# Scores in portions between the turning products, and two small thresholds as two-tensor operations

## The edit

TensorE's order in the loop body is changed. The three chunks of tile 0's scores now stand before the first, second and third group of four turning products; of tile 1's scores two chunks stand before the context product and one behind it. The waits that stood in front of each group of matmuls are kept, as functions of their own. Two small VectorE operations with a constant (negating two values for each row, comparing the counts with the right count) become operations of two tensors, with the constants set once by GpSimd.

```diff
@@ -1745,6 +1745,8 @@
         rc = k.sb(st, "recip", [R, 2, 2])
         count_row = k.sb(st, "count_row", [1, 2, 2, R])
         bad = k.sb(st, "row_bad", [1, 2, R])
+        minus = k.sb(st, "minus_one", [R, 2])
+        right = k.sb(st, "right_count", [1, 1, 1])
         bad_int = k.sb(st, "any_bad_int", [1, 2], I32)
         join = k.sb(st, "join", [R, S])
         joinn = k.sb(st, "join_norm", [R, 2, 2, S])
@@ -1817,6 +1819,10 @@
                 pool.wait_ge(heads_split, 1)
 
                 pool.memset(qp[DC:DA, :, :], 1.0).then_inc(ones_set, 1)
+                pool.wait_ge(ones_set, 1)
+                pool.memset(minus[:, :], -1.0).then_inc(ones_set, 1)
+                pool.wait_ge(ones_set, 2)
+                pool.memset(right[:, :, :], COUNT).then_inc(ones_set, 1)
 
                 own_pool = Chain(pool, masked)
 
@@ -1840,17 +1846,19 @@
                                        stop=True)
                     mm.then_inc(qp_ready, 1)
 
-                def scores(b, t, par, loaded):
+                def score(b, t, par, c):
+                    mm = pe.matmul(k.bank(3 * t + c, 0, K3, p1=R), qp[:, par, t * R:(t + 1) * R],
+                                   cx.t[:, par, c * K3:(c + 1) * K3], start=True, stop=True)
+                    if c == 2:
+                        mm.then_inc(scores_ready, 1)
+
+                def scores_may(b, t, par, loaded):
                     pe.wait_ge(ctx_t_in[par], loaded)
                     pe.wait_ge(qp_moved, b + 1)
                     if since(b, 1):
                         pe.wait_ge(scores_moved, b * 2 + (t - 1))
-                    for c in range(3):
-                        mm = pe.matmul(k.bank(3 * t + c, 0, K3, p1=R), qp[:, par, t * R:(t + 1) * R],
-                                       cx.t[:, par, c * K3:(c + 1) * K3], start=True, stop=True)
-                    mm.then_inc(scores_ready, 1)
-
-                def means(b, par, made):
+
+                def means_may(b, made):
                     for t in range(2):
                         pe.wait_ge(probs_ready[t], b + 1)
                     pe.wait_ge(join_ready, b + 1)
@@ -1858,12 +1866,15 @@
                     pe.wait_ge(qp_moved, made)
                     if since(b, 1):
                         pe.wait_ge(cm_moved, b)
-                    for n in range(KT):
+
+                def means(b, par, part):
+                    for n in range(4 * part, 4 * part + 4):
                         for t in range(2):
                             mm = pe.matmul(k.bank(6 + n // KB, (n % KB) * S, (n % KB + 1) * S, p1=KW),
                                            ex[:, par, t, n * KW:(n + 1) * KW], joinn[:, par, t, :], start=(t == 0),
                                            stop=(t == 1))
-                    mm.then_inc(am_ready, 1)
+                    if part == 2:
+                        mm.then_inc(am_ready, 1)
 
                 def context_means(b, par, loaded):
                     pe.wait_ge(ctx_r_in[par], loaded)
@@ -1876,13 +1887,23 @@
                 def body(i, par, b):
                     coming = i * 32 + 32 if par == 0 else i * 32 + 64
                     if ahead(b, 1):
-                        scores(b + 1, 0, 1 - par, coming)
+                        scores_may(b + 1, 0, 1 - par, coming)
+                        score(b + 1, 0, 1 - par, 0)
                     if since(b, 2):
-                        means(b - 2, par, (b + 2) if ahead(b, 1) else NB)
+                        means_may(b - 2, (b + 2) if ahead(b, 1) else NB)
+                    for part in range(3):
+                        if since(b, 2):
+                            means(b - 2, par, part)
+                        if ahead(b, 1) and part < 2:
+                            score(b + 1, 0, 1 - par, part + 1)
                     if ahead(b, 1):
-                        scores(b + 1, 1, 1 - par, coming)
+                        scores_may(b + 1, 1, 1 - par, coming)
+                        score(b + 1, 1, 1 - par, 0)
+                        score(b + 1, 1, 1 - par, 1)
                     if since(b, 2):
                         context_means(b - 2, par, i * 32)
+                    if ahead(b, 1):
+                        score(b + 1, 1, 1 - par, 2)
                     if ahead(b, 2):
                         queries(b + 2, par)
 
@@ -1890,11 +1911,15 @@
                 pe.wait_ge(ones_set, 1)
                 queries(0, 0)
                 queries(1, 1)
-                scores(0, 0, 0, 32)
-                scores(0, 1, 0, 32)
+                for t in range(2):
+                    scores_may(0, t, 0, 32)
+                    for c in range(3):
+                        score(0, t, 0, c)
                 over_pairs(pe, body)
                 for b in (NB - 2, NB - 1):
-                    means(b, b % 2, NB)
+                    means_may(b, NB)
+                    for part in range(3):
+                        means(b, b % 2, part)
                     context_means(b, b % 2, NB // 2 * 32)
 
             @block.scalar
@@ -1979,6 +2004,7 @@
                 own = Chain(dve, own_s)
                 exact_own = Chain(dve, exact_s)
                 dve.wait_ge(join_in, 16)
+                dve.wait_ge(ones_set, 3)
 
                 def rounds(own_, src, spare, best, last):
 
@@ -1999,14 +2025,15 @@
                     own(mx)
                     best = top[:, par, t, :]
                     rounds(own, cand[:, :], cand[:, :], best, False)
-                    dve.tensor_scalar(neg[:, par, t, :], best[:, 0:TOP:TOP - 1], -1.0, None,
+                    dve.tensor_tensor(neg[:, par, t, :], best[:, 0:TOP:TOP - 1], minus[:, :],
                                       ALU.mult).then_inc(top_found, 1)
 
                 def decide(b, par):
 
                     for t in range(2):
                         dve.wait_ge(count_in[t], b * 16 + 16)
-                    own(dve.tensor_scalar(bad[:, :, :], count_row[:, par, :, :], COUNT, None, ALU.not_equal))
+                    own(dve.tensor_tensor(bad[:, :, :], count_row[:, par, :, :], bcast(bcast(right[:, :, :], 1, 2), 2, R),
+                                          ALU.not_equal))
                     own(dve.tensor_reduce(bad_int[:, :], bad[:, :, :], AX.X, ALU.max))
                     for t in range(2):
                         some = dve.value_load(bad_int[0:1, t:t + 1], min_val=0, max_val=1)
```

## The program it belongs to

```python
scores = q @ k.T + mask                      # 32 sequences x 4 heads x 56 x 1500
topv, topi = jax.lax.top_k(scores, K_TOP)    # K_TOP = 32
...                                          # softmax over the kept 32
out = probabilities @ v                      # the kernel takes the mean of the heads' contexts
```

## Where the time went without the edit

| what | value |
|---|---|
| median of 3 runs | 5245.59 us (5236.64 to 5261.05) |
| profiled execution, its own time | 5248.68 us |
| its span | 5246.7 us, mean granted TensorE clock 0.891 |
| stage of the change, 90 to 780 us of the span | 690 us, granted clock 0.70 |
| engines busy in it | TensorE 602.56, VectorE 524.57, ScalarE 338.67, GpSimd 285.18 us |
| threshold operation (L2002), 300 to 700 us | 39 times, mean 995 ns, shortest in the timeline 0.17 us |

### Profiler output for the unedited kernel

How to read it: one execution, slowest core, us unless ns; L and a number is a source line. 1 busy time by engine, 2 the same in 40 slices (tenths; PEclk the granted TensorE clock), 3 DMA queues, 4 the chain that set the end, 5 groups by cost and what they waited for, 6 DMA issues and landing times. The chain is left out here.

```text
span 5246.7 us, 78802 instructions
## 1 busy us (share of the span) xinstructions
PE 4481.9 (85%) x26254; PEld 3078.8 (59%) x26254; DVE 2778.9 (53%) x6350; ACT 2040.8 (39%) x3390; POOL 716.6 (14%) x667
## 2 busy tenths in 40 slices
PE   6998872489799979689899999999999967776798
PEld 2666661244577755355477777777777644443465
DVE  4777877512655532399355555555555445443543
ACT  4554530234434334421333333333333344444433
POOL 0443440000200000166000000000000011110200
PEclk7676765789799989899899999999999988888899
DMA  1121210011033311000100000000000000000154
GB/s 49 54 58 49 62 36 0 1 56 40 2 94 88 84 46 62 12 1 1 29 19 26 22 22 26 18 26 22 22 26 18 10 7 6 6 6 4 27 153 113
DMA packets 56522, 183.87 MB, mean 35 GB/s; under 512 B 19770, under 2 KB 21629, under 8 KB 56269
## 3 DMA queue, kind: packets, MB, share of 16 engines
q1 hardware_dynamic: 56397, 182.32, 12.1%
HBM read 181.03 MB, written 1.22 MB: 35 GB/s over the span
## 5 line engine op out<-in xcount | busy, mean ns | idle before, releaser
L824 PE MATMUL ps<-ctx_r,probs_t 125*128 125x97 f32 (+2 forms) x7680 | 874.7, 270 | 18.4 <-DVE probs_t L955 18.4
L792 PE MATMUL ps<-ctx_t,q_ctx 97*128 97x500 f32 (+2 forms) x1920 | 875.7, 592 | 8.1 <-ACT probs L895 4.7
L824 PEld LDWEIGHTS ps<-ctx_r,probs_t 125*128 125x128 f32 (+2 forms) x7680 | 842.8, 183 | 26.6 <-DVE probs_t L955 23.5
L945 DVE TENSOR_REDUCE max_parts<-ps 128x1 f32<-128x500 f32 (+2 forms) x960 | 649.5, 677 | 313.5 <-PE ps L792 293.2
L888 ACT COPY probs_t<-ps 125x512 f32<-125x512 f32 (+2 forms) x640 | 324.6, 553 | 1162.0 <-PE ps L805 1159.5
L805 PEld LDWEIGHTS ps<-ident,probs 128*125 128x125 f32 (+2 forms) x3840 | 468.9, 188 | 158.9 <-issue 158.9
L792 PEld LDWEIGHTS ps<-ctx_t,q_ctx 97*128 97x128 f32 (+2 forms) x1920 | 340.7, 183 | 374.7 <-issue 359.0
L895 ACT ACTIVATE probs<-ps,neg_max 128x1500 f32<-128x1500 f32 (+2 forms) x320 | 486.5, 1520 | 79.4 <-DVE neg_max L948 79.4
L805 PE MATMUL ps<-ident,probs 128*125 128x128 f32 (+2 forms) x3840 | 474.4, 273 | 0.0
L1849 PE MATMUL ps<-ctx_t,q_ctx 97*112 97x500 f32 x384 | 258.3, 830 | 72.9 <-ACT scores L1913 64.1
L760 POOL TENSOR_TENSOR q_masked<-work,heads 128x224 f32<-128x224 f32 (+1 forms) x64 | 71.8, 1123 | 1776.2 <-PE ps L781 1776.0
(11 more groups left out here) (381 smaller groups left out, 6167.8 us busy)
## 6 DMA issues: line engine op xcount, KB each, us to landing
ctx_t<-in_ctx_t SPq DMA_DIRECT2D x128, 562.5 KB, 4.2
ctx_r<-in_ctx_r SPq DMA_DIRECT2D x128, 509.2 KB
gate_rows<-gates_l SPq DMA_DIRECT2D x16, 896.0 KB, 5.3
ctx_r<-in_ctx_r SPq DMA_DIRECT2D x128, 59.1 KB
expert_w<-in_L0f_e SPq DMA_DIRECT2D x9, 514.5 KB, 3.4
expert_w<-in_L1f_e SPq DMA_DIRECT2D x8, 514.5 KB, 3.6
enc_ff<-in_L2f_ff SPq DMA_DIRECT2D x4, 514.5 KB, 3.2
count_row<-totals SPq DMA_DIRECT2D x64, 0.4 KB, 1.9
```

Source lines behind the costliest of these rows:

```text
L792: pe.matmul(k.bank(c, 0, K3, p1=RT), qp[:, par, t * RT:(t + 1) * RT], cx.t[:, par, c * K3:(c + 1) * K3], start=True, stop=True).then_inc(s ...
L824: mm = pe.matmul(k.bank(SUM_BANK, 0, DA, p1=RT), pt[:, pb, kt, :], cx.r[:, cpar, kt, :], start=(kt == 0), stop=(kt == KT - 1))
L945: own(dve.tensor_reduce(mxp[:, pb, c:c + 1], k.bank(c, 0, K3, p1=RT), AX.X, ALU.max))
```

## A guess before measuring

TensorE and the chain behind it were taken to set the stage's pace, 21.6 us a sequence; 39 us more at clock 0.66, less 5 us for the thresholds, made +34 us: 5280 us, between 5195 and 5365.

## Measured

New time over old: 1.0334, so slower.

With the change the kernel took 5420.27 us (5418.56 to 5422.15, 4 runs) against 5241.11 us for the kernel before beside it (5236.59 to 5261.05, 4 runs): a ratio of 1.0334, interval 1.0306 to 1.0362. It is 3.3% slower, 179 us.

The account below looks back on a forecast made before the run.

Parts of the forecast that it names:

- Fewer rises of the clock: TensorE in the changed stage: cutting the unbroken runs of scores makes the clock rise less often, mean near 0.66.
- The mean clock of 0.66: TensorE's expected mean granted clock in the stage, down from 0.70: 22.8 us a sequence, 39 us more in all.
- its 13.9 us of work: TensorE's work in one body at full clock, from (21.6 - 1.74) x 0.70.
- The two chunks that it took at 3.2 us: The run of scores cut to two chunks by the change, expected to last about 3.2 us instead of 4.77 us.
- The direction: Whole kernel: slower 0.49, faster by over 0.5% 0.3, within 0.5% 0.21.
- The chain in front of a body: Queries, copy, copy, scores, with 1.74 us of idle TensorE before each body: left as it is by the change.
- The thresholds: VectorE's threshold operation in two-tensor form: if free of GpSimd, at most 23 us won; weighed a third, 5 us off.
- the likelier case: The two-tensor threshold operation on VectorE is still held by GpSimd, and nothing is won.
- The range: Whole kernel's time between 5195 and 5365 us, around the forecast of 5280 us.

## Afterwards

### Why the prediction was right and wrong

**The main cause.** The change broke up the two unbroken runs of three score chunks that TensorE had in each sequence, and TensorE's granted clock stayed at 1.2 GHz for nearly the whole stage: 0.52 on average where it had been 0.70. A sequence takes 27.2 us where it took 21.6 us on average; 5.6 us x 32 is about the 179 us that the kernel lost (5420.27 against 5241.11 us), and in the traces the stage's last context product starts 173.4 us later. With the two threshold operations changed and the old order kept, the kernel took 5250.65 us (ratio 1.0017, at most 1.0032) at a stage clock of 0.70, so the order is the cause of all but that small part.

**Fewer rises of the clock: right.** The prediction expected slower because the runs of scores, behind which the clock rose, are cut. Counted in stretches of 2 us, from below 0.75 to above it, the clock rose 2 times in the stage where it had risen 20 times. Taking one chunk twice in front of the context product, so that three stand together, made the kernel faster in spite of the work (5381.23 us, 20 rises); the same added chunk behind the context product, so that two and two stand together, made it slower (5455.15 us, 5 rises).

**The mean clock of 0.66: the step that failed.** The prediction put it without working it out. It measured 0.52, and this term, priced at 39 us, was worth some 170 us. The sum behind it is not at fault: with 0.52 its 13.9 us of work give 13.9 / 0.52 + 1.74 = 28.5 us a sequence, where 27.2 us were measured. (The two chunks that it took at 3.2 us last 3.63 us at 1.2 GHz.) Two things are missing in the 0.66.

- The other run raises and holds the clock too. The prediction gave the first tile's run, behind the 1.74 us of idle at the start of each body, no price of its own, though 7 of the 20 rises before came in it. Of 22 bodies before that came to that idle at 2.4 GHz, 6 kept it through the run, 3 lost it and had it back by the run's end, and 13 lost it. With the second tile's run whole again and the first tile's still cut, the kernel still took 5397.43 us: the clock rose, and fell again behind the next idle, where one chunk of 1.09 us and then turning products followed. No body was then shorter than 23.2 us, where 11 of 27 had been under 18 us. With the first tile's run whole and the second's cut it took 5392.48 us, with few rises (7), but in three bodies of 16.7 to 17.2 us the clock came back behind the idle. Neither run is worth more than 28 us alone; the two together are worth some 170 us (5420.27 - 5250.65).
- A body at 1.2 GHz repeats itself. There TensorE's work and the idle of 1.74 us behind ScalarE's copy set its length, and bodies of 27.2 us follow one another, so a run that misses the rise in one body can miss it in the next ones. With the second tile's run whole, the clock rose in 9 of 29 sequences; making each body longer by one repeated turning product, the runs unaltered, gave 19 rises and 5379.59 us. With the one chunk taken twice in front of the context product, six equal runs in a row took 5.30, 5.15, 4.95, 4.75, 4.56 and again 5.30 us: the rise came earlier in each of the first five, and the sixth had none. So where a run falls in time matters; what the chip looks at there stays open.

**The direction.** Slower was the likeliest of the three outcomes in the prediction (0.49), and it came for the reason that was given, fewer rises; only the size was far off.

**The chain in front of a body: right.** The prediction said that queries, two ScalarE copies and the next scores stay as they were. The idle in front of nearly every body is 1.74 us after as before.

**The thresholds: right in the likelier case.** The prediction gave the two-tensor form a third of a chance to be free of GpSimd, and 5 us. (0.4 x 32 x 1.7 is 22 us and not 23, and a third of that is 7 us.) It is not free: where it meets GpSimd's product it takes 1.85 us (1.87 us before) and ends with it, at 467.82 against 467.80 us; where it does not meet it, it takes 0.16 us. The Trainium skill, "SBUF — State Buffer", section "Who interferes with whom", says that a VectorE instruction with two SBUF inputs contends with a GpSimd instruction that reads SBUF; this trace agrees. That the second input is the reason is not shown, since the form with one input was held as long. Even free it would probably have won nothing here (argued, not run), since at 1.2 GHz VectorE waits for ScalarE's copy of the next scores (9.35 us in one body of the trace after).

**The range.** Its upper end, 5365 us, has no sum behind it in the prediction, and it leaves out the extreme, a loop that never rises. The trace before had the rows for it: a body of 25.55 us in which the clock did not rise, whose first run still went in part at 2.4 GHz (3.67 us) where the next body's took 5.34 us. That makes 25.55 + 1.67 = 27.2 us for a body wholly at 1.2 GHz, and (27.2 - 21.6) x 32 = 179 us more, close to what was measured.

### What to carry to other kernels

Where TensorE's granted clock switches in a loop, look for what stood in front of each rise and behind each idle before reordering. Here the rises came with unbroken runs of score chunks, and cutting these runs between turning products cost 3.3% with no matmul added. Price the extreme, a loop that stays at the lower clock throughout, from the trace's rows at that clock, and not a small shift of the mean. The VectorE operation that GpSimd held was not freed by giving it a second SBUF input (1.87 us before, 1.85 us after).

### What the runs showed of the hardware

- TensorE was busy 628.22 of 690 us at a mean clock of 0.52, and 602.56 of 690 us at 0.70: being busy, as the profile counts it, did not bring 2.4 GHz. The Trainium skill, "TensorE: Matmul & The Clock Gate", section "What's actually happening", has the gate follow how busy the engine has been recently. By the profile's busy time these rows do not show that: all 107 rises counted in the eight traces came in an unbroken run of scores or at its end, none within turning products, though TensorE is busy in both.
- An idle of 1.74 us was enough to lose 2.4 GHz when one chunk and then turning products followed (1.00, then 0.56 in the next 2 us). When three chunks followed, in the kernel before, 6 of 22 bodies kept 2.4 GHz, 3 lost it and had it back within the run, and 13 lost it.
- Equal runs of three chunks in equal bodies do not all raise the clock: the rise wandered to an earlier place in five successive runs (5.30 us down to 4.56 us) and the sixth went without it (5.30 us).
- Added work made the kernel faster twice: 39 us with one chunk more in the right place, 18 us with one turning product more in each sequence of another order.
